# Two head-wise attentions: the second batch's heads share the slots in which the first batch drains

## The chip, the cores and the metric

The kernel runs on all 8 cores of one Trainium2 chip. Each core works on 2 of the 16 batches and on nothing of the others. The time is the device time of the slowest core, in microseconds, and lower is better.

## What is computed

Four cross-attention blocks follow each other on `x` (16 x 256 x 512, float32) with a context `ctx_2048` of the same shape.

```python
x = L0(x, ctx)   # 16-head attention, q from x, k and v from layernorm(ctx); x + tanh(gate) * (o @ Wo.T)
x = L1(x, ctx)   # one-head attention of width 512, x + alpha * (...)
x = L2(x, ctx)   # RWKV block: time mix (a scan over 256 steps), then channel mix
x = L3(x, ctx)   # 16-head attention, q from layernorm(x), k and v from ctx; then layernorm and MLP 512-2048-512
```

The two head-wise attentions, L0 and L3, have this core (L0; L3 has biases and other inputs):

```python
Q, K, V = [t.reshape(B, T, 16, 32).transpose(0, 2, 1, 3) for t in (x @ Wq.T, a @ Wk.T, a @ Wv.T)]
attn = softmax(where(mask, einsum('bhtd,bhsd->bhts', Q, K) * 32 ** -0.5, -inf))
out = einsum('bhts,bhsd->bhtd', attn, V)     # 16 heads of 32
```

## The kernel before

The program is one chain of stages, separated by barriers of all engines: attention A (L0), `wide_attention` (L1), `time_mix` and `channel_mix` (L2), attention E (L3), and `mlp` (the rest of L3). Float32 products that need full precision are done in three products of a high and a low part, each of a type that TensorE takes at full rate: `product` (L168 on) issues hi*hi, hi*lo and lo*hi. A high part is a copy that rounds, made by ScalarE; the low part is the difference, made by VectorE or GpSimd. `Split` (L237 on) holds this for weights: `high` is ScalarE's copy of a weight of 128 x 2048 (L260), `low` VectorE's subtraction, `low_on_pool` GpSimd's (L266).

**The attention** (`attention`, L368 on) works on two batches. The order of its work on each engine is written out by hand, as turns of 20 slots (`TURNS`, `SLOTS = H + 4`). Every engine's program is a loop over turns `c` and slots `s` in which it issues what is due there, so each engine runs its own instructions in this order and waits on semaphores for the others.
- Turn 0 makes Q, K and V of batch 0 (`front`, in A `opening`). Turn 1 makes those of batch 1, in slots 0 to 17, beside the heads of batch 0. Turn 2 has the heads of batch 1, beside the out-projection of batch 0 (`out_part`, TensorE in slots 4 to 7, VectorE's eviction in 7 and 9). Turn 3 has the out-projection of batch 1.
- A head goes through the slots like this. TensorE makes the scores of two heads in every even slot (`scores`, L483). VectorE adds the mask and takes the extreme of the row (`softmax`, L792). ScalarE takes the exp with its sum (`exp`, L666). Two slots later (`LAG = 2`) TensorE transposes the probabilities (`transpose_p`, L499) into the single bank `tb`, from which VectorE (even heads, L802) or ScalarE (odd heads, L676) copies them; the next transpose waits for that copy. After every fourth head TensorE multiplies with V (`values`, L524). The reciprocals of the sums are computed for half the heads at a time and spread over 512 columns by a VectorE copy (`reciprocal`, L909 and L913), transposed (`spread_sums`, L509), copied by ScalarE (`copy_spread`, L683) and multiplied into the result (`normalize`, L920). ScalarE and VectorE then make the high and low part for the out-projection (L750, L890).
- So heads 0 to 15 take slots 0 to 15, and slots 16 to 19 of each turn finish heads 14 and 15, the second half's sums and the last values product. Batch 1's head 0 begins in slot 0 of turn 2.

**Beside turns 2 and 3** runs the start of the next stage, by an object with one method per engine that is called with the number of the slot counted from the start of turn 2, 0 to 39 (`ahead`).
- In A it is `Fold`: four weights of the next stage are fetched by SyncE when the last Q, K and V products are done, split into parts (high in slots 3, 5, 7, 9 on ScalarE, low there on GpSimd), and multiplied into two 512 x 512 products. These are eight blocks on TensorE in slots 8 to 15, each evicted one slot later.
- In E it is `MlpFront`. Six MLP weights are fetched in the same place. `HIGH_AT = {4: 0, 7: 1, 10: 2, 13: 3, 17: 4}` gives the slot of each weight's high part (ScalarE) and low part (GpSimd). The layer norm of batch 0's result has its statistics on VectorE in slot 9 with the root on GpSimd, the application on VectorE in slot 10 (L305), the transposes, scaling and parts in slots 11 and 12 (L1845, L1851, L1855). Eight up-projections follow on TensorE from slot 14 on, evicted one slot later (L1905), and GELU from slot 24 on. Both stages reuse the banks of the out-projection.

The root of a layer norm is two small instructions on GpSimd (L297, L299), for which VectorE waits before it applies the norm (`norm_apply`, L301 to L306). GpSimd works through its queue in order; in E this queue also has the additions of a bias row to `X` (L957) in slots 2 and 4 of turns 2 and 3.

## Time and profile before

| what | us |
|---|---|
| time of the kernel before, median of 2 runs | 691.27 |
| the two runs | 690.2 and 692.35 |
| the profiled execution, its own time | 693.35 |
| its span on the slowest core (6) | 691.6 |
| spans of the 8 cores | 665.8 to 691.6 |
| TensorE busy | 596.4, 86% of the span |
| VectorE busy | 381.6, 55% |
| ScalarE busy | 262.5, 38% |
| GpSimd busy | 153.3, 22% |

The rows and the page are of core 6. Times in a row are microseconds from the start of the span, unless they are marked ns. PE is TensorE, PEld its weight load, DVE VectorE, ACT ScalarE, POOL GpSimd and SP SyncE. The time of the execution is 1.75 us more than its span. Attention A takes the span's part from about 10 to 148 us, attention E from about 458 to 613, and the MLP what follows. Turn 2 begins at 80 in A and at 538 in E.

### The profile page before, as it was taken

The numbers are of one execution on the slowest core, as the hardware profiler recorded it, in microseconds if no ns is written. First come the engines' busy times: TensorE is split into PE (matmuls) and PEld (weight loads), VectorE is DVE, ScalarE is ACT, GpSimd is POOL, SyncE is SP. The second block draws the span as 40 slices with busy tenths as digits, with TensorE's granted clock in tenths as the row PEclk, the third lists the DMA queues.
The fourth block names the chain that finished last, engine by engine and source line by source line (L and its number), as shares of the span: only waits on it lengthen the run. The fifth ranks groups of instructions, "written<-read, shape, count | busy, mean of one in ns | idle before, by whom it ended". The sixth has DMA issues, their size and how long they took to land. (4 is left out here: it accounts for less than half of the span.)

```text
span 691.6 us, 9071 instructions; the slowest of 8 cores (665.8 to 691.6 us)
## 1 busy us (share of the span) xinstructions
PE 596.4 (86%) x3417; PEld 458.0 (66%) x3417; DVE 381.6 (55%) x768; ACT 262.5 (38%) x611; POOL 153.3 (22%) x92
## 2 busy tenths in 40 slices
PE   4879899879989997999964669997989778988997
PEld 4777577668857685566732246547867557967996
DVE  3765645422444267978989774655566463156111
ACT  2647585413120211122214031324385675348221
POOL 1000064011000112765655420000100252411000
PEclk9999989989865687677985759997999896999999
DMA  8600340008200254334567602501000820040000
GB/s 247 186 2 1 109 136 1 1 30 233 95 2 0 73 126 108 90 94 126 123 151 206 185 1 89 185 0 65 1 1 1 253 113 2 1 115 23 32 1 30
DMA packets 31227, 56.02 MB, mean 81 GB/s; under 512 B 5888, under 2 KB 10608, under 8 KB 31184
## 3 DMA queue, kind: packets, MB, share of 16 engines
q1 hardware_dynamic: 30032, 54.40, 28.1%
q10 hardware_dynamic: 1152, 1.05, 0.6%
q8 instruction: 27, 0.44, 0.2%
q14 instruction: 16, 0.13, 0.1%
HBM read 53.35 MB, written 2.10 MB: 80 GB/s over the span
## 5 line engine op out<-in xcount | busy, mean ns | idle before, releaser
L1110 POOL TENSOR_TENSOR weights_raw<-C_S,C_rT 128x1024 f32<-128x1024 f32 x31 | 66.4, 2142 | 58.9 <-DVE C_K L1581 56.7
L266 POOL TENSOR_TENSOR weights_lo<-weights_raw,weights_lo 128x2048 fp32r<-128x2048 f32 x6 | 27.5, 4578 | 127.3 <-ACT weights_lo L260 127.3
L1165 PE MATMUL vbank<-C_mix,weights_raw 128*128 128x256 f32 x192 | 55.7, 457 | 0.0
L1165 PEld LDWEIGHTS vbank<-C_mix,weights_raw 128*128 128x128 f32 x192 | 44.1, 234 | 11.4 <-issue 3.4
L173 PE MATMUL bank<-E_sides_lo,weights_lo 128*128 128x256 f32 x312 | 44.0, 302 | 3.1 <-PEq L277 1.9
L173 PEld LDWEIGHTS bank<-E_sides_lo,weights_lo 128*128 128x128 f32 x312 | 41.8, 208 | 5.3 <-issue 3.9
L666 ACT ACTIVATE A_late_raw<-A_late_raw,A_smin 128x256 f32<-128x256 f32 x64 | 32.0, 502 | 31.0 <-DVE A_smin L792 30.8
L1571 DVE TENSOR_TENSOR weights_raw<-weights_raw,vbank 128x1024 f32<-128x1024 f32 x32 | 38.8, 1211 | 4.2 <-DMA weights_raw<-act_vT 4.0
L1272 PE MATMUL bank<-weights_raw,C_gather 128*32 128x256 f32 x256 | 25.2, 483 | 17.7 <-POOL weights_raw L1110 11.9
L666 ACT ACTIVATE E_late_raw<-E_late_raw,E_smin 128x256 f32<-128x256 f32 x64 | 31.9, 502 | 20.6 <-DVE E_smin L792 20.4
L1591 DVE TENSOR_TENSOR_SCAN C_S<-bank,C_K 128x512 f32<-128x512 f32 x32 | 38.8, 1214 | 1.4 <-ACT bank L1353 1.4
L792 DVE CUSTOM_DVE_ANT_0 A_late_raw<-vbank,A_late_raw 128x256 f32<-128x256 f32 x64 | 24.3, 419 | 27.3 <-PE vbank L483 27.2
L792 DVE CUSTOM_DVE_ANT_0 E_late_raw<-vbank,E_late_raw 128x256 f32<-128x256 f32 x64 | 24.3, 419 | 22.3 <-PE vbank L483 22.3
L499 PE MATMUL bank<-ident,E_late_raw 128*128 128x128 f32 x128 | 22.5, 304 | 10.4 <-ACT E_late_raw L676 4.5
L2503 DVE TENSOR_TENSOR F_hp_lo<-F_h,F_hp_hi 128x512 fp32r<-128x512 f32 x16 | 12.0, 759 | 34.2 <-ACT F_hp_hi L2489 34.2
L1507 DVE SCALAR_TENSOR_TENSOR C_mix<-vbank,vectors,C_sx 128x256 f32<-128x256 f32 x32 | 13.8, 477 | 25.3 <-PE vbank L1177 25.0
L499 PE MATMUL bank<-ident,A_late_raw 128*128 128x128 f32 x128 | 21.1, 290 | 6.9 <-DVE A_late_raw L802 3.5
L173 PE MATMUL bank<-A_sides_lo,weights_lo 128*128 128x256 f32 (+1 forms) x132 | 24.9, 343 | 2.4 <-DVE A_V L868 2.4
L1272 PEld LDWEIGHTS bank<-weights_raw,C_gather 128*32 128x32 f32 x256 | 6.5, 122 | 30.6 <-issue 14.9
L499 PEld LDWEIGHTS bank<-ident,E_late_raw 128*128 128x128 f32 x128 | 15.4, 153 | 16.7 <-ACT E_late_raw L666 8.9
L1581 DVE TENSOR_TENSOR C_K<-weights_raw 128x508 f32<-128x508 f32 x32 | 24.6, 767 | 0.0
L173 PEld LDWEIGHTS bank<-A_sides_lo,weights_lo 128*128 128x128 f32 x132 | 20.3, 203 | 4.7 <-issue 3.0
(365 smaller groups left out, 1412.4 us busy)
## 6 DMA issues: line engine op xcount, KB each, us to landing
weights_raw<-act_vT SPq DMA_DIRECT2D x32, 512.0 KB
weights_raw<-in_L_xattn_fc_w SPq DMA_DIRECT2D x3, 1024.0 KB, 10.2
E_late_raw<-in_L_xattn_proj_w SPq DMA_DIRECT2D x2, 1024.0 KB, 9.4
Z_raw<-in_xT SPq DMA_DIRECT2D x2, 512.0 KB, 11.9
A_raw<-in_ctx SPq DMA_DIRECT2D x2, 512.0 KB, 8.6
A_late_raw<-in_L_WqT SPq DMA_DIRECT2D x4, 256.0 KB, 7.3
A_late_raw<-in_L_WkT SPq DMA_DIRECT2D x2, 512.0 KB, 9.6
A_late_raw<-in_L_WvT SPq DMA_DIRECT2D x2, 512.0 KB, 11.3
```

The lines of the kernel that those rows point to most:

```text
L173: ins = PE.matmul(out, lhs[x], rhs[y], start=first and i == 0 and j == 0, stop=last and i == n - 1 and j == 2)
L266: POOL.tensor_tensor(self.pairs[i][1], self.raws[i], self.pairs[i][0].bitcast(F32), ALU.subtract).then_inc(*self.lo.inc())
L499: ins = PE.transpose(tb[:, kt * T + t * P:kt * T + (t + 1) * P], sm[h % NS][:, t, kt * P:(kt + 1) * P], ident[:, :])
L666: ins = ACTE.activation(sm[h % NS][:, t, :], sm[h % NS][:, t, :], ACT.Exp, scale=-1.0, bias=smin_t[:, t, h:h + 1], accum_out=ssum[:, t, h: ...
L792: DVE.tensor_tensor_reduce(out=sm[h % NS][:, t, :], in0=sb[h % NS][:, t * T:(t + 1) * T], in1=mb[b % 2][:, :], scale=1.0, scalar=FMAX, op0 ...
L1110: engine.tensor_tensor(Vk[N % NV][:, :, :].rearrange("p j (t e) -> p j t e", e=2), Sx[N % NX][:, :, :, None].broadcast_to([P, JQ, TP, 2]), ...
L1165: ins = PE.matmul(bank[:, c * T:(c + 1) * T], w[:, k, m * P:(m + 1) * P], xT[:, k, :], start=k == 0, stop=k == KC - 1)
L1272: ins = PE.matmul(YB[32 * j:32 * (j + 1), G % 2 * T:(G % 2 + 1) * T], gather[:, q, :], Vk[N % NV][:, j, :], start=q == 0, stop=q == QN - 1)
L1507: ins = DVE.scalar_tensor_tensor(mf[i % 3][:, m, :], bank[c2][:, c * T:(c + 1) * T], stack[:, KC * f + m:KC * f + m + 1], sx[:, m, :], ALU ...
L1571: DVE.tensor_tensor(Vk[N % NV][:, :, :], Vk[N % NV][:, :, :], kb[g // 2][:, None, g % 2 * T:(g % 2 + 1) * T].broadcast_to([P, JQ, T]), ALU ...
L1581: DVE.tensor_tensor(Kp[N % NX][:, :, 1:TP], v[:, :, 0:T - 2:2], v[:, :, 1:T - 2:2], ALU.add).then_inc(*paired_dve.inc())
L1591: DVE.tensor_tensor_scan(Sx[N % NX][:, :, :].rearrange("p j t -> p (j t)"), WB[:, :], Kp[N % NX][:, :, :].rearrange("p j t -> p (j t)"), 0 ...
```

## The change

Batch 1's heads are laid 16 slots behind batch 0's, so that its heads 0 to 3 run in slots 16 to 19 of turn 1, and turn 2 keeps only 16 slots. All work that goes by heads (scores, softmax, exp, transposes, copies, values, sums, normalisation) asks `own_slots` which batch and which of its 20 slots a slot holds. In a shared slot batch 0's part comes first within each kind of work. The count for `ahead` goes on without a gap, so that turn 3 now begins with its slot 16. The first half of the sums is now waited for by its own signal (`rsum`) before batch 1 writes over it. The eviction of the out-projection on VectorE goes from slots 7 and 9 to 6 and 8.

In E the MLP's start is moved by one or two slots, and the high parts of weights 1, 2 and 3 are made by GpSimd, right ahead of their low parts (`both_on_pool`). The wait on `self.lo(2)` ahead of weight 3 is tied to `XPOSE_AT + 2` and moves with it from slot 13 to 12.

```diff
+            def both_on_pool(self, i):
+
+                POOL.wait_ge(*self.fetched[i](1))
+                POOL.tensor_copy(self.pairs[i][0], self.raws[i]).then_inc(*self.hi_pool.inc())
+                POOL.wait_ge(*self.hi_pool(self.hi_pool.n))
+                POOL.tensor_tensor(self.pairs[i][1], self.raws[i], self.pairs[i][0].bitcast(F32), ALU.subtract).then_inc(*self.lo.inc())
+
             def low_on_pool(self, i):
 
-                POOL.wait_ge(*self.hi(self.lo.n + 1))
+                POOL.wait_ge(*self.hi(self.lo.n + 1 - self.hi_pool.n))
...
                 TURNS, SLOTS = range(B + 2), H + 4
+
+                def slots(c):
+
+                    return range(SLOTS if c < 2 or c == B + 1 else H)
+
+                def past_turn_1(c, s):
+
+                    return H * (c - 2) + s
+
+                def own_slots(c, s):
+
+                    at = SLOTS * c + s if c < 2 else 2 * SLOTS + H * (c - 2) + s
+                    return [(b, at - SLOTS - H * b) for b in range(B) if 0 <= at - SLOTS - H * b < SLOTS]
...
                     for c in TURNS:
-                        for s in range(SLOTS):
-                            heads = 0 <= c - 1 < B
-                            if heads and s - LAG in (SPREAD_AT, H):
-                                spread_sums(c - 1, (s - LAG) // H)
-                            if heads and s < H and s % HP == 0:
-                                scores(c - 1, s // HP)
-                            if heads and LAG <= s < H + LAG:
-                                transpose_p(c - 1, s - LAG)
+                        for s in slots(c):
+                            for b, n in own_slots(c, s):
+                                if n - LAG in (SPREAD_AT, H):
+                                    spread_sums(b, (n - LAG) // H)
+                            for b, n in own_slots(c, s):
+                                if n < H and n % HP == 0:
+                                    scores(b, n // HP)
+                            for b, n in own_slots(c, s):
+                                if LAG <= n < H + LAG:
+                                    transpose_p(b, n - LAG)
...
                             if c >= B:
-                                ahead.pe(s + SLOTS * (c - B))
+                                ahead.pe(past_turn_1(c, s))
...
-                        if h == 0 and b:
-                            ACTE.wait_ge(*rsum(2 * b))
+                        if h % HALF == 0 and b:
+                            ACTE.wait_ge(*rsum(2 * b - 1 + h // HALF))
...
-                        elif s in (7, 9):
+                        elif s in (6, 8):
                             t = s // 2 - 3
                             DVE.wait_ge(*om(2 * o + t + 1))
...
-            HIGH_AT = {4: 0, 7: 1, 10: 2, 13: 3, 17: 4}
-            STATS_AT, APPLY_AT, XPOSE_AT, UP_AT, NU = 9, 10, 11, 14, NI // 2
+            HIGH_AT, ON_POOL = {4: 0, 7: 1, 9: 2, 12: 3, 17: 4}, (1, 2, 3)
+            STATS_AT, APPLY_AT, XPOSE_AT, UP_AT, NU = 8, 9, 10, 12, NI // 2
...
-                if s in self.HIGH_AT:
+                if s in self.HIGH_AT and self.HIGH_AT[s] not in self.ON_POOL:
                     self.split.high(self.HIGH_AT[s])
...
                 if s in self.HIGH_AT:
                     if s == self.XPOSE_AT + 2:
                         POOL.wait_ge(*self.lo(2))
-                    self.split.low_on_pool(self.HIGH_AT[s])
+                    if self.HIGH_AT[s] in self.ON_POOL:
+                        self.split.both_on_pool(self.HIGH_AT[s])
+                    else:
+                        self.split.low_on_pool(self.HIGH_AT[s])
```

The loops of ScalarE, VectorE and GpSimd change as TensorE's does.

## Rows read from the trace of the kernel before

**Rows 1.** Spans and clock of the cores: the slowest.
```profile
core 6: 691.6 us, clock 0.859
```

**Rows 2.** Busy time by windows of core 6; PEclk is the granted clock, 1.00 is 2.4 GHz.
```profile
core 6: us, PE busy (x) PEld busy (x) DVE busy (x) ACT busy (x) POOL busy (x), PEclk, DMA share, GB/s
76.40:89.40 13.00, 8.48 (x84) 6.36 (x82) 8.08 (x28) 7.77 (x22) 0.00 (x0) 0.90 0.72 201
89.40:101.50 12.10, 12.10 (x79) 8.93 (x77) 4.10 (x15) 9.67 (x21) 9.19 (x2) 0.83 0.41 134
...
133.20:139.90 6.70, 2.83 (x29) 1.58 (x27) 3.86 (x7) 2.94 (x5) 0.00 (x0) 1.00 0.01 2
533.70:546.70 13.00, 8.47 (x83) 6.31 (x82) 8.08 (x28) 7.72 (x25) 0.00 (x0) 0.90 0.69 191
546.70:558.90 12.20, 12.20 (x79) 9.01 (x77) 4.04 (x15) 7.92 (x18) 4.57 (x1) 0.82 0.95 311
558.90:580.40 21.50, 15.18 (x111) 10.29 (x109) 15.06 (x48) 16.51 (x42) 11.08 (x5) 0.71 0.01 3
580.40:595.40 15.00, 15.00 (x133) 14.25 (x129) 1.28 (x3) 6.21 (x12) 4.74 (x2) 0.96 0.00 1
...
82.00:86.00 4.00, 1.47 (x17) 1.05 (x14) 3.80 (x15) 3.18 (x12) 0.00 (x0) 1.00 0.99 305
86.00:90.00 4.00, 2.79 (x21) 2.26 (x20) 2.55 (x11) 4.00 (x10) 0.00 (x0) 0.60 0.99 237
```

**Rows 3.** Timeline of TensorE in A: start, length, what [idle before, releaser].
```profile
79.58 0.63 PE L509 MATMUL bank<-ident,A_late_raw 128*128 128x128 f32 x4 [0.78 <-ACT A_late_raw L676]
...
83.83 0.66 PE L499 MATMUL bank<-ident,A_late_raw 128*128 128x128 f32 x4 [1.36 <-ACT A_late_raw L666]
85.66 0.63 PE L499 MATMUL bank<-ident,A_late_raw 128*128 128x128 f32 x4 [1.17 <-DVE A_late_raw L802]
...
88.64 1.08 PE L499 MATMUL bank<-ident,A_late_raw 128*128 128x128 f32 x4 [1.21 <-ACT A_late_raw L676]
...
139.95 7.37 PE L173 MATMUL bank<-weights_lo,A_late_lo 128*128 128x512 f32 x24 [2.27 <-DVE A_late_lo L890]
```

**Rows 4.** The same of E: two even transposes with no filler between.
```profile
558.87 0.66 PE L499 MATMUL bank<-ident,E_late_raw 128*128 128x128 f32 x4
...
562.45 0.63 PE L499 MATMUL bank<-ident,E_late_raw 128*128 128x128 f32 x4 [0.41 <-ACT E_late_raw L676]
```

**Rows 5.** Groups of instructions by form: busy us, mean ns, idle before.
```profile
L666 ACT ACTIVATE E_late_raw<-E_late_raw,E_smin 128x256 f32<-128x256 f32 x64 | 31.9, 502 | 20.6 <-DVE E_smin L792 20.4
L676 ACT ACTIVATE E_late_raw<-bank 128x512 f32<-128x512 f32 x16 | 9.4, 588 | 11.3 <-PE bank L499 11.3
...
L802 DVE COPY E_late_raw<-bank 128x512 f32<-128x512 f32 x16 | 11.0, 688 | 13.2 <-PE bank L499 13.2
```

**Rows 6.** VectorE: two instructions beside a GpSimd one, and E's spread copies.
```profile
110.62 2.10 DVE L913 COPY A_late_raw<-A_rsum 128x512 f32<-128x512 f32 x1
...
569.58 2.06 DVE L1855 TENSOR_TENSOR E_sides_lo<-E_sides_raw,E_sides_lo 128x512 fp32r<-128x512 f32 x1 [2.86 <-ACT E_sides_lo L1851]
...
L913 DVE COPY E_late_raw<-E_rsum 128x512 f32<-128x512 f32 x4 | 1.7, 427 | 0.1
```

**Rows 7.** GpSimd: a low part in E, and groups of one-input and no-input instructions.
```profile
559.16 4.56 POOL L266 TENSOR_TENSOR weights_lo<-weights_raw,weights_lo 128x2048 fp32r<-128x2048 f32 x1 [5.87 <-ACT weights_lo L260]
...
L144 POOL TENSOR_SCALAR_AFFINE_SELECT ident<-ident 128x128 f32<-128x128 f32 x1 | 0.3, 293 | 0.2 <-POOL ident L142 0.2
L142 POOL MEMSET ident<- 128x128 f32 x1 | 0.2, 205 | 0.3 <-POOLq L2669 0.3
...
L2669 POOL MEMSET const-bfloat16-1.0<- 128x1 bf16 x1 | 0.1, 102 | 0.0
```

**Rows 8.** Time mix: an apply (L305) beside a GpSimd instruction, and one alone.
```profile
399.96 2.13 POOL L1110 TENSOR_TENSOR weights_raw<-C_S,C_rT 128x1024 f32<-128x1024 f32 x1
...
400.03 2.80 DVE L305 TENSOR_SCALAR C_xn<-X,C_agg,C_rstd 128x512 f32<-128x512 f32 x2 [0.91 <-POOL C_rstd L299]
434.56 1.00 DVE L305 TENSOR_SCALAR C_xn<-X,C_agg,C_rstd 128x512 f32<-128x512 f32 x2 [1.21 <-POOL C_rstd L299]
```

More of the change, by code:

```diff
@@ L649, in pe_program @@
                                 out_part(c - 2, s)
-                            if heads and s >= HG + LAG and (s - HG - LAG) % HG == 0:
-                                values(c - 1, (s - HG - LAG) // HG)
+                            for b, n in own_slots(c, s):
+                                if n >= HG + LAG and (n - HG - LAG) % HG == 0:
+                                    values(b, (n - HG - LAG) // HG)
                             if c >= B:
-                                ahead.pe(s + SLOTS * (c - B))
+                                ahead.pe(past_turn_1(c, s))
                 def act_program():
@@ L752, in act_program @@
                     for c in TURNS:
-                        for s in range(SLOTS):
-                            heads = 0 <= c - 1 < B
-                            if heads and s - LAG in (SPREAD_AT, H):
-                                copy_spread(c - 1, (s - LAG) // H)
+                        for s in slots(c):
+                            for b, n in own_slots(c, s):
+                                if n - LAG in (SPREAD_AT, H):
+                                    copy_spread(b, (n - LAG) // H)
                             if first and c == 1 and s == 4:
@@ L759, in act_program @@
                                 ACTE.activation(tg[:, :], gate[:, :], ACT.Tanh).then_inc(*ready.inc())
-                            if heads and s < H:
-                                exp(c - 1, s)
-                            if heads and LAG <= s < H + LAG and (s - LAG) % 2:
-                                copy_pT(c - 1, s - LAG)
+                            for b, n in own_slots(c, s):
+                                if n < H:
+                                    exp(b, n)
+                            for b, n in own_slots(c, s):
+                                if LAG <= n < H + LAG and (n - LAG) % 2:
+                                    copy_pT(b, n - LAG)
                             if first and c == 0:
@@ L776, in act_program @@
                             if c >= B:
-                                ahead.act(s + SLOTS * (c - B))
+                                ahead.act(past_turn_1(c, s))
                 def dve_program():
@@ L922, in dve_program @@
                     for c in TURNS:
[L923 to L932 removed]
+                        for s in slots(c):
+                            for b, n in own_slots(c, s):
+                                if n < H:
+                                    softmax(b, n)
+                            for b, n in own_slots(c, s):
+                                if LAG <= n < H + LAG and (n - LAG) % 2 == 0:
+                                    copy_pT(b, n - LAG)
+                            for b, n in own_slots(c, s):
+                                if n in (HALF + 2, H + 1):
+                                    reciprocal(b, n // H)
+                                if n == SPREAD_AT + LAG + 1:
+                                    normalize(b, 0)
                             if c >= 2 and s == 0:
@@ L952, in pool_program @@
                     for c in TURNS:
-                        for s in range(SLOTS):
+                        for s in slots(c):
                             if c >= 2 and not first and s in (2, 4):
@@ L960, in pool_program @@
                             if c >= B:
-                                ahead.pool(s + SLOTS * (c - B))
+                                ahead.pool(past_turn_1(c, s))
                 sp_program()
```

15 lines of the change are left out of this document (3 added, 12 removed).

## The prediction

> **What bounds the kernel now.** I read first the spans by core, then the page's slices, then windows over the two attention stages, then TensorE's timeline there, and last the rows of GpSimd and VectorE side by side. Core 6 is the slowest, 691.6 us; its granted TensorE clock is 0.859 over the span [rows 1]. The change edits all cores alike, so I take what core 6 gains as the gain of the metric.
>
> TensorE is busy 86% of the span. In the two stages that the change edits it is the engine to watch, because one order of slots is written out for it and the next stage starts when it is done. The windows cut the attentions A and E at the places where the schedule changes [rows 2]. The reader is to see two kinds of rows: those where busy equals the length (a filler product in every slot: 89.4 to 101.5, 580.4 to 595.4), and those with holes. A's have 13.0 - 8.48 = 4.5 us of idle from slot 16 of turn 1 to the first out-projection, and 6.7 - 2.83 = 3.9 us at the end: 8.4. E's have 13.0 - 8.47 = 4.5 and 21.5 - 15.18 = 6.3: 10.8. Each hole is followed by a row of low granted clock: 0.90 and 0.83 in A, 0.90, 0.82 and 0.71 in E, which are stretches at 1.2 in place of 2.4 GHz. A's 12.1 us at 0.83 do 2.1 us less work than at 1.0; with the scores and transposes ahead of them I count 2.7 us lost in A. E has 12.2 x 0.18 = 2.2, with those ahead of it 2.4, and 21.5 x 0.29 = 6.2, of which I count 5.5 as the busy part: 7.9. What the change can win is in these four numbers: 8.4 + 2.7 in A, 10.8 + 7.9 in E.
>
> Why the holes are there is in TensorE's timeline [rows 3]: with batch 0 draining, a transpose waits for the copy of the one before (0.78 us), then batch 1's first transposes wait for their exp (1.36), VectorE's copy (1.17) and ScalarE's copy (1.21). The same chain drains batch 1, and 2.27 us pass from the last values product to the out-projection, over the chain normalise, high part, low part; that leaves 3.87 - 2.27 = 1.6 for the waits of batch 1's transposes 14 and 15 and its last spread.
>
> **The slots.** Batch 1's head n now shares a slot with batch 0's head n + 16, so slots 16 to 19 of turn 1 carry both. Turn 2 has 16 slots with heads 4 to 19 of batch 1. The fillers keep their slots of turn 2, so they meet heads four later: the out-projection of batch 0 stands beside heads 8 to 11 (before: 4 to 7), A's eight fold products beside 12 to 19 (before 8 to 15), E's eight up-projections beside 16 to 19 and the first four slots of turn 3. No instruction of TensorE goes or comes. Heads 4 to 7 lose their filler and run at the pace of the chain alone.
>
> That pace has a row. Between two even transposes with nothing beside them, 558.87 and 562.45, pass 3.58 us [rows 4]: transpose 0.66, VectorE's copy 0.69, softmax 0.42, two exps of 0.49, ScalarE's copy 0.60, and hand-overs [rows 5]. In heads 4 to 7 VectorE also has the normalisation of batch 0 or a low part in that chain (0.69 each, part of it beside other work), so I take 3.9 us a pair; TensorE has 1.7 to 2.7 us of work in it.
>
> **A after.** Laid out slot by slot from 76.4 us: scores of batch 1 (0.9) go before transpose 14, transpose 15 follows the V product, the spread transpose waits 1.2 us for ScalarE's copy (which stands behind exp 1 now), and then one wait of about 1.0 us stands ahead of each of transposes 1 or 2, 3, 4 and 6 (0.65, 1.05, 1.15, 1.05 by the layout). From there on TensorE is full: fillers cover transposes 14 and 15, so the 1.6 us are gone. The 2.27 us stay and become about 2.5, since ScalarE's eviction of fold product 7 (0.6) now stands ahead of the high parts in its order. Sum of idle: 1.2 + 3.9 + 2.5 + 0.4 of small gaps = 8.0, against 8.4. What is won is the clock: in the sparsest 4.5 us of the new stretch TensorE's records cover 2.2 us, a half. Before, it fell to 0.60 in the window behind one with 1.47 busy of 4.00, and did not fall in the window from 133.2 with 2.83 busy of 6.7 [rows 2]. So I take it as staying at 2.4 GHz: 2.7 us saved. A: 8.0 - 8.4 - 2.7 = -3.1.
> The weights of the fold are as they were by ScalarE and GpSimd, and just in time: low part 1 ends near 104.8 by the layout, product 0 wants it at 105.4. The copy that spreads the reciprocals (0.43 [rows 6]) comes at slot 6, under a GpSimd instruction. One row shows what that does: at 110.62 it took 2.10. It would then hold the spread transpose by up to 1.7 us; I count 0.7. A: -2.4, bounds -5 (nothing held, less idle than laid out) and +0.5 (the clock falls, and held).
>
> **E after.** The same overlap up to slot 8: idle 5.1 against 4.5, and the clock stays up through the out-projection: 2.4 us saved. Then heads 12 to 15 have no filler, and statistics, root, apply and transposes of the MLP's first input start beside them. Before this took 21.5 us for heads 8 to 15; now only four heads are left, but two chains are longer.
> ScalarE loses three high parts of 1.90 us. It has slack there, so that alone is worth nothing. GpSimd gets them: its queue is now low part 0 (4.56), copy and low part 1, root (0.9 from statistics to apply [rows 8]), copy and low part 2, copy and low part 3. The trace has no copy of a tile by it. Bounds by its rows: a memset of 128 columns takes 0.205 and of one column 0.102, 0.8 ns per column, so 1.7 us for 2048; the two-input subtraction takes 4.56; a one-input select lies between, (0.293 - 0.102)/127 = 1.5 ns, 3.1 us [rows 7]. A copy computes nothing and is nearest to the memset: I take 2.0. By the Trainium skill (GPSIMD Engine Reference, "Elementwise — side-by-side cycle accounting") such a body costs 1.03 cycles per element at 1.2 GHz, an estimate of 1.8 us; by it the sum would be 0.2 us less.
> Low part 0 starts at 554, low part 1 ends near 565.3. By the layout scores 12 end at 563.0, VectorE's softmax 12, copy 10 and eviction of X at 565.1 and the statistics at 566.7, so the root is not held: rstd at 567.8. Then GpSimd goes straight on with copy 2, and VectorE's apply (two instructions) meets it. Rows of the time mix show the same meeting: an apply at 400.03, right behind a root and beside a GpSimd instruction of 2.13, took 2.80 for the pair, which with nothing beside it takes 1.00 [rows 8]. So the pair waits out the copy and ends near 570.7. The next transpose waits 2.8 us, because the head's softmax and copies queue behind the apply on VectorE. The low part of aT (0.69) meets subtraction 2, as one did before at 569.58 (2.06) [rows 6], to about 574.5, and everything of head 15 queues behind it. Up-projection 0 starts near 579.5 in place of 580.4, and behind it is all that was there (four up-products to go with two transposes, spread and values, then four, then the out-projection), with the last clock fall shorter. E's idle by the layout: 5.1 + 12.1 = 17.2 and about 1.6 of clock, together 18.8, against 10.8 + 7.9 = 18.7. E: 0, bounds -4 (VectorE gets in first each time) and +7 (the third rival).
> Copy 3 waits for aT's low parts (the wait that stood at slot 13 moves to 12), ends with its low part by about 586 and is wanted by up-product 6 near 599: hidden by 13 us. High part 4 on ScalarE moves behind up-product 4, about 596; low part and bias addition on GpSimd end by 605, wanted at 608. The evictions of X one slot earlier (6 and 8) cost nothing: VectorE has idle there. SyncE's six fetches wait for the last V product and start 0.9 us later; the weights lie ready well before the slots that read them.
>
> **Sum.** The profiled execution took 693.35 us, 1.75 outside its span. 693.35 - 2.4 - 0 = 690.95. It lies 2.1 above the median of the runs, 691.27; less 2.4 that is 688.8.
>
> **Rivals.** (1) VectorE's and GpSimd's meetings go well, that is, VectorE gets in between copy and subtraction for both applies and the low parts, and A's spread copy is not held: E -2.5 to -4, A -3 to -4, about 684.5. For it: E's four spread copies took 0.43 each, none was held [rows 6]. Against it: GpSimd has little idle from 554 to 586 now, where it sat 5.87 us idle before low part 1 [rows 7].
> (2) No change: the clock falls in heads 4 to 7 after all, which gives back 2.4 to 2.7 in A or in E, the rest being as forecast: 691.3. For it: the layout there has half the activity of the old stretch with filler. Against it: the window from 133.2.
> (3) Slower: GpSimd's longer queue holds the apply. Place: VectorE's wait for rstd and the two applies in turn 2, slot 9. If the second apply doesn't get in between copy and subtraction 2, it waits 4.56 more, of which 3.6 reach up-product 0, as the low part no longer waits by itself; that alone gives 692. If the copy takes 4.6 too, low part 1 ends at 568, the root 1.1 later, and the pair ends at 578: E +7, 695.5 with A as forecast. It turns into a loss from a copy of some 3 us. By the Trainium skill (GPSIMD Engine Reference, "Key points") GpSimd shares SBUF interfaces with VectorE where VectorE has two SBUF inputs or a 2-port mode, and the trace agrees: 2.06 for 0.69 and 2.10 for 0.43, both beside a GpSimd instruction.
>
> **How the numbers follow.** Forecast 0.45 (own range 686.5 to 690.5), (1) 0.2, (2) 0.15, (3) 0.2. The range from 683 to 695 leaves out about 1 in 10 on each side together with what spreads over runs (690.2 to 692.35). Two per cent, about what a measurement of this kernel can tell from no change, is 13.8 us; no case reaches 677.4 or 705.1, so faster 0.02, same 0.96, slower 0.02.
>
> **What would show it.** A: no wait of TensorE at transposes 14 and 15 of batch 1, granted clock 1.0 through the out-projection, last product of A 2 to 3 us earlier. E: four waits of about 1 us, then one near 2.8 ahead of transpose 12 and one over 3 ahead of 14; a GpSimd copy of 2.0; applies of over 1 us; up-product 0 at the old time. The forecast is wrong if the copy takes over 3 us, if the second apply takes over 4, or if the clock falls in turn 2's first slots.

## The result and the profile after

The changed kernel takes 702.15 us (median of 27 runs), the kernel before 691.01 (26 runs beside it). The ratio is 1.0131, with a 95% interval of 1.0074 to 1.0188: of 691 us that is 9.1 us more, 5.1 to 13.0 (the medians of all runs are 11.1 apart). The forecast was 688.8, 2.4 us less than before, with a range up to 695. By the bound of 2% the result is no change, by its own interval it is a loss.

In some executions of either kernel some cores show a lower granted clock than the others and take longer, so the ratio leaves out the executions most affected, and the stages are read from cores whose clock over the span was above 0.883 (called the clean cores below). Of a run two things are given. One is the mean span of its clean cores over all executions, with a 95% interval that counts every core singly. The other is two stage lengths, from the stage's first exponential to the start of its last addition to X, as a mean over the clean cores of the profiled execution. For the kernel before, the span is that of its runs beside the experiments, where it came to 668.1 to 668.5 each time. The changed kernel was not run again beside them; where a run is compared with its 677.0, that steadiness is relied on. The profiled execution took 713.09 us; its slowest core, 6, is not clean, core 4 is:

```profile
core 4: 677.4 us, clock 0.901
...
core 6: 711.4 us, clock 0.827
```

| | clean cores, us | A, us | E, us |
|---|---|---|---|
| before | 668.4 ± 0.5 | 107.6 | 115.9 |
| after | 677.0 ± 0.8 | 112.4 | 121.0 |

Clean cores of one execution differ by up to about 3 us in A and 2 in E, so a stage mean is good to about 1 us (an estimate from that spread). A and E are 9.9 us longer together; the stages between them (329.4 before, 326.2 after) and the last one (74.5, 74.7) are no longer than they were. So the loss is in the two attentions, about half in each. Windows over A and E of core 4, first of the kernel before:

```profile
37.30:144.20 106.90, 96.64 (x720) 75.27 (x718) 55.35 (x182) 62.97 (x175) 18.42 (x4) 0.95 0.12 40
472.60:588.50 115.90, 102.38 (x828) 84.12 (x826) 53.77 (x183) 71.44 (x190) 26.25 (x9) 0.91 0.16 55
```

and of the changed kernel, with the stretch behind the out-projection in A, the stretch of E that answers to the window 558.9:580.4 in [rows 2], and the one that answers to the first windows of A there (columns as in [rows 2]: length, TensorE busy, weight load, VectorE, ScalarE, GpSimd, granted clock, DMA share):

```profile
38.50:151.50 113.00, 99.59 (x719) 77.19 (x718) 57.65 (x180) 62.68 (x175) 18.30 (x4) 0.92 0.12 38
479.50:599.60 120.10, 102.24 (x828) 83.17 (x826) 63.85 (x183) 66.32 (x187) 32.59 (x12) 0.90 0.16 53
105.00:120.80 15.80, 11.62 (x48) 9.23 (x48) 6.18 (x17) 8.68 (x18) 5.87 (x3) 0.68 0.01 2
550.70:571.20 20.50, 11.23 (x55) 8.48 (x56) 13.85 (x24) 7.30 (x20) 11.42 (x6) 0.50 0.00 1
74.50:87.00 12.50, 11.40 (x92) 8.08 (x88) 5.68 (x22) 7.20 (x23) 0.00 (x0) 0.86 0.43 117
```

TensorE runs the same products. In A it is idle for 13.4 us instead of 10.3 and busy 3.0 us longer for the same work, at a lower clock; in E it is idle for 17.9 us instead of 13.5. VectorE's busy time rises by 2.3 us in A and by 10.1 in E, though it has no work that it did not have before. That is the column to follow. The timelines of the engines of core 4 in A, put together by time, around the spread copy that answers to the first row of [rows 6]:

```profile
97.01 9.14 POOL L274 TENSOR_TENSOR weights_lo<-weights_raw,weights_lo 128x2048 fp32r<-128x2048 f32 x2 [65.20 <-ACT weights_lo L261]
...
101.64 4.79 DVE L940 COPY A_late_raw<-A_rsum 128x512 f32<-128x512 f32 x1
...
107.01 0.41 DVE L819 CUSTOM_DVE_ANT_0 A_late_raw<-vbank,A_late_raw 128x256 f32<-128x256 f32 x1
...
107.46 0.51 ACT L691 ACTIVATE A_late_raw<-A_late_raw,A_smin 128x256 f32<-128x256 f32 x1 [5.30 <-DVE A_smin L819]
...
108.46 0.57 ACT L701 ACTIVATE A_late_raw<-bank 128x512 f32<-128x512 f32 x1
...
109.18 1.09 PE L531 MATMUL bank<-ident,A_late_raw 128*128 128x128 f32 x4 [4.23 <-ACT A_late_raw L701]
...
112.54 5.15 PE L173 MATMUL bank<-weights_lo 128*128 128x512 f32 x12
```

The first row is GpSimd's low parts 0 and 1, the second of which begins at about 101.6 (97.01 and half of 9.14). VectorE's spread copy comes to its turn at 101.64 and ends at 106.43, 0.3 us after that low part. Behind it in VectorE's order stand an eviction of the out-projection (0.74) and the softmax of head 11, behind that on ScalarE its exponential (5.30 us idle), and behind that the copy of head 9, which releases the spread transpose. TensorE is idle for 4.23 us, and what follows runs at half clock: fold product 0 takes 5.15 us for 12 matmuls, the other products of its form 3.0. The same in E, which answers to [rows 4, 7, 8]:

```profile
551.50 0.72 POOL L307 TENSOR_TENSOR F_rstd<-F_rstd,mhalf 128x2 f32<-128x2 f32 x1
...
552.18 1.89 POOL L267 CAST weights_lo<-weights_raw 128x2048 fp32r<-128x2048 f32 x1
552.34 6.65 DVE L313 TENSOR_SCALAR E_raw<-X,F_agg,F_rstd 128x512 f32<-128x512 f32 x2
...
553.23 1.09 PE L521 MATMUL bank<-ident,E_late_raw 128*128 128x128 f32 x4 [2.58 <-ACT E_late_raw L701]
554.15 4.57 POOL L269 TENSOR_TENSOR weights_lo<-weights_raw,weights_lo 128x2048 fp32r<-128x2048 f32 x1
...
559.14 1.09 PE L208 MATMUL bank<-ident,E_raw 128*128 128x128 f32 x4 [2.96 <-DVE E_raw L313]
...
564.84 1.09 PE L521 MATMUL bank<-ident,E_late_raw 128*128 128x128 f32 x4 [2.47 <-ACT E_late_raw L701]
...
567.04 4.93 PE L173 MATMUL bank<-E_sides_lo,weights_lo 128*128 128x256 f32 x24 [1.11 <-DVE E_sides_lo L1884]
```

Two applies that take 1.00 us alone take 6.65: they begin beside GpSimd's copy of weight 2 and end at 558.99, 0.3 us after the subtraction that follows it. One by one, the first took 2.00 and ended after the copy; the second came at 554.27, 0.12 us behind the subtraction, and took 4.73. Up-product 0 starts 87.5 us after the stage's first exponential; in the kernel before it did after 83.8 (556.35 less 472.6 on core 4). For 20.5 us around it the granted clock is 0.50.

By the Trainium skill (SBUF — State Buffer, "Who interferes with whom") of a VectorE instruction in a 2-port mode and a GpSimd instruction the one that issues first has the shared ports to its end, and the other waits all that time. The trace agrees: 0.43 became 4.79 beside a subtraction of 4.57, and the two applies met a GpSimd instruction each, 1.89 and 4.57, and took 2.00 and 4.73.

### The profile page after: what moved, and what is told of

Its sections match the earlier page's. It is cut to its first block and busy times, and to the rows that moved or that the text cites. A ratio compares the mean times of both kernels' runs of the same rounds, so it can differ in the third digit from the quotient of the medians.

```text
span 711.4 us, 9073 instructions; the slowest of 8 cores (670.5 to 711.4 us)
## 1 busy us (share of the span) xinstructions
PE 611.1 (86%) x3417; PEld 468.4 (66%) x3417; DVE 393.1 (55%) x768; ACT 257.4 (36%) x608; POOL 159.4 (22%) x95
## 5 line engine op out<-in xcount | busy, mean ns | idle before, releaser
L274 POOL TENSOR_TENSOR weights_lo<-weights_raw,weights_lo 128x2048 fp32r<-128x2048 f32 x4 | 18.2, 4573 | 138.0 <-ACT weights_lo L261 138.0
L521 PE MATMUL bank<-ident,A_late_raw 128*128 128x128 f32 x128 | 24.3, 323 | 3.3 <-DVE A_late_raw L829 2.1
```

The source lines that it names most:

```text
L274: POOL.tensor_tensor(self.pairs[i][1], self.raws[i], self.pairs[i][0].bitcast(F32), ALU.subtract).then_inc(*self.lo.inc())
L521: ins = PE.transpose(tb[:, kt * T + t * P:kt * T + (t + 1) * P], sm[h % NS][:, t, kt * P:(kt + 1) * P], ident[:, :])
```

## The experiments

Theory H: the loss is these two holds, each with the queue behind it. Its rivals are given with each run. "Changed" is the changed kernel; a diff is against it unless another base is named. Ratios are to the kernel before, beside which each was run.

### One stage at a time

The new order in the first attention alone, the last with the order, the slots and ScalarE's high parts of before:

```diff
+                OVERLAP = first
-                    return range(SLOTS if c < 2 or c == B + 1 else H)
+                    return range(SLOTS if c < 2 or c == B + 1 or not OVERLAP else H)
...
+                    if not OVERLAP:
+                        return [(c - 1, s)] if 0 <= c - 1 < B else []
...
-            HIGH_AT, ON_POOL = {4: 0, 7: 1, 9: 2, 12: 3, 17: 4}, (1, 2, 3)
-            STATS_AT, APPLY_AT, XPOSE_AT, UP_AT, NU = 8, 9, 10, 12, NI // 2
+            HIGH_AT, ON_POOL = {4: 0, 7: 1, 10: 2, 13: 3, 17: 4}, ()
+            STATS_AT, APPLY_AT, XPOSE_AT, UP_AT, NU = 9, 10, 11, 14, NI // 2
```

> The new order of heads in the first attention alone; the last attention and the three weights' high parts are the kernel before's. On the undisturbed cores the first attention went from 107 us to 111-114 us (first exponential to last output addition) and the last from 116 to 120-122. Theory H (two VectorE instructions, each held behind a pair of GpSimd passes, cost each stage its time): each stage is slower by itself, so this is 4 to 6 us slower than the kernel before, with the first attention at 111-114 and the last at 116. Rival M (a loss that only comes with both, such as the disturbed clock of one die from having more columns per microsecond): less than 1 us slower than before. Rival E (the loss is the last attention's, and the longer first one only looks so on the profiled execution): within 1 us of before, first attention at 107-109.

The other run has `OVERLAP = not first` and the last stage's constants of the change.

> The new order and the three high parts on GpSimd in the last attention alone; the first is the kernel before's. Theory H: 4 to 5 us slower than the kernel before, last attention at 120-122 us, first at 107; together with the run that changes only the first this makes up the 9 us of the whole. Rival M: less than 1 us slower. Rival A (all of the loss is the first attention's, and the later stage's length is covered): within 1 us of before.

Measured: first alone 672.8 ± 1.0 on the clean cores (+4.4), A 112.5, E 116.6; last alone 674.0 ± 1.0 (+5.6), A 108.4, E 120.8. Each stage loses by itself, and the two make up the whole (10.0 for 8.6, each difference uncertain by 1 to 1.5). The rivals that put all of it in one stage, or need both changes, are out.

### The first attention: who holds the spread copy

Two cures for one suspected cause. In one the copy moves to ScalarE:

```diff
+                    def spread_copy(b, c2):
...
+                        ACTE.activation(spread.rearrange("p t (h d) -> p t h d", d=HD),
+                                        rsum_t[:, :, mine, None].broadcast_to([P, NT, HALF, HD]), ACT.Copy).then_inc(*spread_out.inc())
...
+                                if n in (HALF + 3, H + 2):
+                                    spread_copy(b, n // H)
...
-                        DVE.tensor_copy(spread.rearrange("p t (h d) -> p t h d", d=HD),
-                                        rsum_t[:, :, mine, None].broadcast_to([P, NT, HALF, HD])).then_inc(*spread_out.inc())
```

> The changed kernel with the copy that spreads the reciprocal sums done by ScalarE instead of VectorE, all eight of them. In the changed kernel the copy at 101.6 us took 4.79 us on VectorE instead of 0.43, with softmax, exponential, ScalarE's copy and the spread transpose queued behind it, and the clock at half for 10.2 us after it. Theory H: the first attention comes to 107-109 us instead of 111-114 and the kernel is 3.5 to 6 us faster than the changed one; ScalarE pays up to 1.2 us for each copy beside work it has anyway, at most 1 us of it on the path. Rival R (new order and clock): the copy runs at its own length, but TensorE waits for the exponentials as long, and the clock falls all the same: at most 1.5 us comes back. Rival S (ScalarE is the engine that sets the pace of the heads, so four more copies per attention cost): no faster, or up to 3 us slower.

In the other it stays where it is, and GpSimd starts its second low part after it:

```diff
+                            if first and past_turn_1(c, s) == 5:
+                                POOL.wait_ge(*spread_out(3))
                             if c >= B:
                                 ahead.pool(past_turn_1(c, s))
```

> The changed kernel, in which GpSimd starts its second low part of the first attention only after VectorE has made the spread copy (which stays on VectorE). Theory H (the copy was held behind GpSimd's two low parts, and the queue behind it and the low clock followed from that): the copy takes 0.4 to 2 us again instead of 4.79, the first attention comes to 105-109 us instead of 111-114, as with the copy on ScalarE, and the undisturbed cores to 672-673.5 (677.0 in the changed kernel). Rival T (what helped in the run with the copy on ScalarE was a shorter queue on VectorE, not GpSimd): the first attention stays at 111 or more. Rival G (the low part is now late for fold product 0): TensorE waits for GpSimd there, 109-111.

Measured: on ScalarE, 672.8 ± 1.4, A 108.1, E 120.5. With the wait, 671.7 ± 1.1 (ratio 1.0092, 1.0062 to 1.0121), A 106.4, E 120.6. The timeline with the wait, core 5:

```profile
94.17 4.63 POOL L274 TENSOR_TENSOR weights_lo<-weights_raw,weights_lo 128x2048 fp32r<-128x2048 f32 x1 [62.97 <-ACT weights_lo L261]
...
98.80 0.43 DVE L940 COPY A_late_raw<-A_rsum 128x512 f32<-128x512 f32 x1
...
99.30 9.17 POOL L274 TENSOR_TENSOR weights_lo<-weights_raw,weights_lo 128x2048 fp32r<-128x2048 f32 x2 [0.50 <-DVE A_late_raw L940]
...
101.98 0.63 PE L531 MATMUL bank<-ident,A_late_raw 128*128 128x128 f32 x4
...
104.26 0.63 PE L521 MATMUL bank<-ident,A_late_raw 128*128 128x128 f32 x4 [0.75 <-ACT A_late_raw L708]
104.64 3.02 PE L173 MATMUL bank<-weights_lo 128*128 128x512 f32 x12
```

GpSimd waits 0.50 us, the copy takes 0.43 again, the spread transpose has no wait, and fold product 0 begins 66.7 us after the first exponential (104.64 less 37.90) where it began at 74.0 in the changed kernel, and takes 3.02. A hold of 4.36 us had cost 6 us of the stage: 4.23 of waiting ahead of the spread transpose, and by the lower clock 2.1 on fold product 0 alone (5.15 for 3.02). This run changes only when GpSimd begins. So a shorter queue on VectorE is not needed for the cure, and the new order does harm here only by bringing the two instructions together.

The gain of the order itself, with the last attention of before:

> The new order in the first attention alone, with GpSimd waiting for the spread copy; the last attention as in the kernel before. The run with both holds removed had the first attention at 104-108 us against 107-109 before. If that gain of 1 to 2.5 us is the new order's own: the undisturbed cores at 666-667.5 against 668.4, ratio 0.997-0.999: faster than both kernels, though by less than 2%. If it came from the copy on ScalarE: 668-669.5.

> The new order in the first attention alone, with all spread copies on ScalarE; the last attention otherwise as in the kernel before. First attention at 104-107 us as in the run with both holds removed; the last attention's own copy was 0.43 us on VectorE and is about 0.6 us on ScalarE, so it stays at 115.5-116.5. Undisturbed cores at 666-667.5, as in the run beside it.

> Control: the kernel before with all spread copies on ScalarE. There one copy of the first attention was held 2.10 us at 110.62 (0.43 alone) and one of the last 2.06. If the copy on ScalarE has a worth of its own, it shows here: up to 1.7 us in each stage, undisturbed cores at 666-667. Theory H says that these two copies held up nothing on TensorE's path for more than a microsecond: 667.5-669, the same as the kernel before (668.4).

Measured: with GpSimd's wait 667.0 ± 0.7 beside 668.1 ± 0.5, ratio 1.0000 (0.9976 to 1.0024), A 106.0, E 116.4. With the copies on ScalarE 668.1 ± 0.7, ratio 0.9999 (0.9973 to 1.0025), A 106.7, E 117.9. The kernel before with the copies on ScalarE 671.7 ± 0.9, ratio 1.0057 (1.0034 to 1.0079), A 108.5, E 117.3. Once nothing is held, the new order takes some 1.6 us off the first attention (106.0 against 107.6; against the 108.4 of the run with the last stage alone changed it is 2.4); on the whole time that is too little to show. The last two expectations were missed. The copy on ScalarE, which looked like a cure, is a cost by itself: against the kernel before (A 107.6, E 115.9) the control is 0.9 us longer in A and 1.4 in E, and the run with the new order in the first attention has E at 117.9 where GpSimd's wait leaves it at 116.4. The control loses 3.6 us in all; where the other 1.3 are, no stage shows.

### The last attention

GpSimd waits until VectorE has applied the LayerNorm:

```diff
+                    if s == self.APPLY_AT:
+                        POOL.wait_ge(*self.nrm(NT))
                     if self.HIGH_AT[s] in self.ON_POOL:
                         self.split.both_on_pool(self.HIGH_AT[s])
```

> The changed kernel, in which GpSimd starts on the last stage's weight 2 only after VectorE has applied the LayerNorm of the rows (one wait more on GpSimd). In the changed kernel the pair of applies took 6.65 us where one alone takes 1.00, ended after GpSimd's low part, and TensorE waited 3.0 us for it, then 2.5 and 1.1 more. Theory H: the pair takes 2.0 to 2.5 us, the transposes behind it start about 4 us sooner, the last attention comes to 116-117.5 us, and the kernel is 3.5 to 5 us faster than the changed one (ratio to the kernel before about 1.006 instead of 1.013). Rival R (the new order is what costs, as batch 1's heads have too little beside them and the clock falls to half for 20.5 us): the pair goes fast, TensorE waits as long for something else, and at most 1.5 us comes back. Rival G (GpSimd's queue is now the bound, and parts 2 and 3 come later): TensorE waits for a low part, and it is no faster than the changed kernel.

Measured: 674.9 ± 1.0, E 118.6 (ratio 1.0124, 0.9851 to 1.0397: the interval holds both no loss and all of it). The timeline of core 1:

```profile
549.54 0.99 DVE L313 TENSOR_SCALAR E_raw<-X,F_agg,F_rstd 128x512 f32<-128x512 f32 x2
...
550.60 1.89 POOL L267 CAST weights_lo<-weights_raw 128x2048 fp32r<-128x2048 f32 x1 [1.19 <-DVE E_raw L313]
...
556.25 1.38 DVE L1884 TENSOR_TENSOR E_sides_lo<-E_sides_raw,E_sides_lo 128x512 fp32r<-128x512 f32 x1 [4.00 <-ACT E_sides_lo L1880]
...
559.73 1.08 PE L521 MATMUL bank<-ident,E_late_raw 128*128 128x128 f32 x4 [4.22 <-ACT E_late_raw L701]
```

The applies take 0.99, GpSimd pays 1.19 us of waiting, and half of the stage's loss is back: 2.1 to 2.4 us, where theory H had said 3.5 to 5. The other half has another cause, and it is in these rows: VectorE now stands 4.00 us idle at the low part of the rows (the MLP front's), waiting for ScalarE's high part, and the softmax of head 15 is behind it; TensorE waits 4.22 us for the copy that this queue holds up. In the changed kernel, where TensorE had already waited 2.96 us for the held applies, the same wait was 2.47.

> The changed kernel with both edits: the spread copy on ScalarE, and GpSimd waiting for the apply before weight 2. Alone they gave back 4.3 and 2.1 us of the span of the undisturbed cores (677.0 in the changed kernel, 668.4 in the kernel before). If the two holds are separate costs: 670.5 on the undisturbed cores, 2 us above the kernel before, first attention at 106-110 us, last at 117.5-119. If they overlap (one stall hiding the other): 672 or more.

> The changed kernel with the high parts of weights 1 to 3 back on ScalarE. Theory H (VectorE's apply is held behind GpSimd's copy and subtraction that now stand together): ScalarE's copy comes first and GpSimd's low part 2 still begins near the apply, so the hold is shorter by the 1.9 us copy but not gone; the last attention comes to 118-120 us and the undisturbed cores to 675-676 (677.0 in the changed kernel). Rival Q (ScalarE's queue was the reason the three parts went to GpSimd: its 1.9 us copies now stand ahead of exponentials 13 to 15): the exponentials come later and the stage stays at 120-122 or grows.

> The changed kernel with the MLP front at the slots it had before (statistics 9, apply 10, transposes 11; up-products 13, one earlier than before) and all high parts on ScalarE: of the last stage only the order of the heads is new. Theory L: the transposes then fall behind head 15's softmax, so nothing of the head's chain is queued behind the rows' low part; the last attention comes to 116-119 us, the undisturbed cores to 673-675. Rival O (the overlapped order itself costs: batch 1's last heads have nothing beside them but their own chain): 120 us or more, whatever stands in the slots.

Measured: both holds removed (copy on ScalarE, wait for the apply) 669.9 ± 0.9, ratio 1.0051 (1.0018 to 1.0084), A 105.5, E 118.3: the two are separate costs. High parts on ScalarE (`ON_POOL = ()`), 676.1 ± 1.0, ratio 1.0165 (1.0117 to 1.0213), A 112.8, E 119.4. Slots of before (`HIGH_AT` 4, 7, 10, 13, 17, `ON_POOL = ()`, statistics, apply, transposes and up-products from 9, 10, 11 and 13, the last one earlier than before), 673.8 ± 1.0, ratio 1.0105 (1.0055 to 1.0156), A 112.1, E 117.4. The expectation for the high parts was wrong in its reason: there the applies took 1.00 us, not held at all, since GpSimd waited for ScalarE's high part of weight 2 and began only after them; and the stage still kept about 3 us of its loss. So taking the copies off GpSimd removes the hold and leaves the rest; how much of the rest is the queue behind the rows' low part and how much rival Q (ScalarE's own copies ahead of its exponentials) this run does not separate. With the rows' chain one slot later most of the loss is gone, in the same new order of heads: the order by itself is not what costs.

The second cause by itself, first on top of the run with both holds removed (that base has the spread copies on ScalarE):

```diff
-                if s in (self.XPOSE_AT, self.XPOSE_AT + 1):
-                    self.low(0, s - self.XPOSE_AT)
+                if s in (self.XPOSE_AT + 1, self.XPOSE_AT + 2):
+                    self.low(0, s - self.XPOSE_AT - 1)
```

> The run with both holds removed, in which VectorE forms the two low parts of the rows one slot later, so behind the softmax of head 15 instead of ahead of it. In the run with only the apply freed, VectorE stood 4.0 us idle at that low part (waiting for ScalarE's high part), with softmax 15, its exponential, ScalarE's copy and the transposes (4.22 us idle of TensorE) behind it. Theory L (this queueing is what is left of the last attention's loss): 3 to 4 us less in the last attention, 115-116 us, and the undisturbed cores 2.5 to 4 below the run with both holds removed. Rival P (the high part on ScalarE stands ahead of exponential 15 all the same, and the up-product then waits for the low parts): at most 1 us.

Measured: 668.6 ± 1.0, ratio 1.0021 (0.9990 to 1.0052), E 117.4, on four cores 116.0 to 116.1. The expectation had 3 to 4 us less in the stage by theory L and at most 1 by rival P; it is 0.9 less (118.3 to 117.4), and 1.3 on the span for 2.5 to 4. So theory L has the direction, and the size is nearer to rival P's. Then the same steps one by one, with both waits on GpSimd and the spread copies back on VectorE:

> The changed kernel with two waits on GpSimd and nothing else: for the spread copy in the first attention, for the apply in the last. If the two holds are separate: first attention 105-107 us, last 117.4-119.3, undisturbed cores at 669.5-670.5 (kernel before 668.1, changed kernel 677.0).

> The run with two waits, in which VectorE also forms the rows' low parts behind the softmax of head 15. Theory L (VectorE's idle wait at that low part held the softmax): last attention at 115-117 us, undisturbed cores at 667-668.5. Rival P (ScalarE's scale and high part stand ahead of exponential 15 all the same): at least 117, undisturbed cores less than 1 us under the run with two waits.

> As the run before it, and ScalarE's scale and high part of the rows one slot later too, behind exponential 15. Rival P: exponential 15 runs at once, TensorE's idle time ahead of the transposes of head 14 (1.9 to 4.2 us) goes, and the last attention is 1 to 3 us shorter than in the run with the low parts alone moved. Against it (theory U): the up-products wait for scale, high and low parts, which now come later by about the same time; the last attention is then the same or up to 1.5 us longer.

| | clean cores, us | ratio (95%) | A, us | E, us |
|---|---|---|---|---|
| two waits on GpSimd | 668.9 ± 0.9 | 1.0018 (0.9978 to 1.0058) | 105.7 | 118.2 |
| and low parts one slot later | 666.4 ± 0.7 | 0.9960 (0.9925 to 0.9996) | 105.9 | 117.0 |
| and scale and high part later | 667.7 ± 0.8 | 0.9991 (0.9964 to 1.0019) | 106.0 | 116.3 |

The kernel before had 668.5 ± 0.5 beside them. The same place with the low parts later (core 1), and with scale and high part later too (core 0):

```profile
548.28 0.41 DVE L819 CUSTOM_DVE_ANT_0 E_late_raw<-vbank,E_late_raw 128x256 f32<-128x256 f32 x1
...
552.18 0.49 ACT L691 ACTIVATE E_late_raw<-E_late_raw,E_smin 128x256 f32<-128x256 f32 x1
552.30 1.88 DVE L1886 TENSOR_TENSOR E_sides_lo<-E_sides_raw,E_sides_lo 128x512 fp32r<-128x512 f32 x1 [3.26 <-ACT E_sides_lo L1882]
...
553.88 0.63 PE L521 MATMUL bank<-ident,E_late_raw 128*128 128x128 f32 x4 [2.19 <-ACT E_late_raw L701]
...
556.08 5.41 PE L173 MATMUL bank<-E_sides_lo,weights_lo 128*128 128x256 f32 x24 [1.58 <-DVE E_sides_lo L1886]
```

```profile
548.85 0.63 PE L521 MATMUL bank<-ident,E_late_raw 128*128 128x128 f32 x4 [0.34 <-ACT E_late_raw L701]
...
552.63 5.49 PE L173 MATMUL bank<-E_sides_lo,weights_lo 128*128 128x256 f32 x24 [3.15 <-DVE E_sides_lo L1886]
```

With the low parts later, softmax 15 runs at 548.28, ahead of the wait, and TensorE's 4.22 us become 2.19; its exponential still stands behind ScalarE's high part (552.18), as rival P said. With that moved too, this wait is 0.34, and the up-product's grows from 1.58 to 3.15, as theory U said. The stage is 0.7 us shorter on the mean, between what the two expected. The wait changes its place, and the whole kernel gains nothing that can be told from chance.

In the means over the cores E's loss of 5.1 us (115.9 to 121.0) is so made up: 2.4 the held applies, 1.2 the low parts ahead of the softmax, 0.7 the scale and high part ahead of the exponential, and 0.8 not placed. The clean cores of one execution fall into groups almost 2 us apart (with the low parts later, 116.1 to 116.3 on five cores and 118.1 to 118.2 on three), so the two smaller steps are less sure than the first. On the cores of the shorter group alone E is 120.1 in the changed kernel, 117.4 to 117.7 with the two waits, 116.1 to 116.3 with the low parts later and 115.8 to 116.2 with scale and high part later, against 115.9 before: the first two steps stand, the third does not.

The run with the low parts later is 0.4% faster than the kernel before (0.04 to 0.75%) and faster than the changed kernel. That interval only just leaves out 0, and the two runs nearest to it (1.0021 with the spread copies on ScalarE, 0.9991 with scale and high part later) include it, so a gain over the kernel before is likely and small, not shown.

## Why the prediction was wrong

**Where to look, and the pace.** The loss came in the two stages named and nowhere else. The waits of about 1 us ahead of batch 1's transposes were there (0.98, 1.01 and 0.94 in A), transposes 14 and 15 of A had none, the GpSimd copy took 1.89 to 2.11 for the 2.0 taken, the root was not held, and the gap ahead of A's last products was 2.61 for "about 2.5".

**The step that failed in A: "I count 0.7".** The meeting was foreseen, and its price taken from one row, the copy that took 2.10 [rows 6]. That copy came in late in a GpSimd instruction. On core 4 of the kernel before:

```profile
104.76 4.60 POOL L266 TENSOR_TENSOR A_sides_lo<-A_sides_raw,A_sides_lo 128x2048 fp32r<-128x2048 f32 x1 [1.45 <-ACT A_sides_lo L260]
...
107.53 2.10 DVE L913 COPY A_late_raw<-A_rsum 128x512 f32<-128x512 f32 x1
```

The copy begins 2.8 us into an instruction of 4.60; its surplus is what happened to be left of that one, not a bound. The bound was the whole of the instruction it meets, 4.56 [rows 7], and the layout itself had low part 1 end at 104.8, so from the copy's slot on nearly all of it was still to come. Measured: held 4.36 us, and 6.0 us on the stage (112.4 against 106.4 with GpSimd's wait), since an eviction, a softmax, an exponential and a copy queue behind it and the clock falls.

Without the hold the layout was good in its times: fold product 0 at 66.7 us after the first exponential, 66.8 by the layout (105.4 less 38.6). The stage is then 1.2 to 1.9 us shorter than before, for a forecast of 3.1. The forecast had 2.7 of these from the clock and 0.4 from less idle time. For the clock, the heads without a filler kept 1.00 as forecast (87:101 on core 4, so not rival 2 in A), but ahead of them, where the batches share slots, it still fell: the window 74.5:87 has 0.86, so 1.75 us are lost there. In the 23.7 us of the stage around that place the clock was 0.86 on core 4 of the kernel before (73.3:97) and is 0.93 in the changed one (74.5:98.2), so about half of the saving came. Over the whole stage the clean cores' mean clock is 0.95 in the kernel before and in the run with GpSimd's wait, and TensorE is idle 1.3 us less and busy as long (96.9 and 97.1): the gain that is left is in idle time, and not in the clock from which the prediction had it.

**The step that failed in E: "so the pair waits out the copy".** The pair also waited out the subtraction: 6.65 us. That is the third rival's first half, "if the second apply doesn't get in between copy and subtraction 2, it waits 4.56 more", with 692 as its time: E up by 3.6, measured 4.4 to 5.1 (121.0 against the 116.6 and 115.9 that E takes with the old order). It had a chance of 0.2, which was too low as the layout stood: nothing in GpSimd's order makes it wait between the copy and the subtraction, and here the second apply came 0.12 us after it. With the hold away 2.4 us come back, half of the stage's loss. The queue behind the rows' low part was in the layout, as the wait of "over 3 ahead of 14"; it measures 4.22 with the hold away, and moving the low parts gives back 1.2 us.

**The term that failed in E: "about 1.6 of clock".** The forecast let idle time grow by 6.4 us (10.8 to 17.2) and paid for it with 6.3 us of clock (7.9 to 1.6). Measured on core 4, idle time grew by 4.3 (13.5 to 17.9), hold included, and TensorE's busy time, in which the clock's saving would show, went from 102.38 to 102.24. So the idle time was not priced too low; the saving of clock failed to come. Around the applies the granted clock was 0.50 for 20.5 us with 11.23 of it busy, up to 5.6 us instead of 1.6. The run with two waits on GpSimd, core 7, A and E:

```profile
38.10:143.20 105.10, 95.74 (x720) 73.87 (x718) 53.46 (x180) 62.51 (x175) 18.36 (x4) 0.97 0.13 41
467.20:584.60 117.40, 100.57 (x828) 82.36 (x827) 59.65 (x183) 66.49 (x187) 32.62 (x12) 0.94 0.15 55
```

In the 28 us of E that begin 64 us after its first exponential the clock is 0.76 in the kernel before (536.6:564.6, core 4), 0.63 in the changed one (543.5:571.5, core 4) and 0.82 here (531.2:559.2), and TensorE's busy time of the stage is 100.57. So the hold turned a saving into a loss, but without it the saving is 1.8 us of busy time and not 6.3. Why the clock stays low for the rest, no run shows.

**The sum.** Forecast -2.4 and 0; measured +4.8 and +5.1 by the stages (8.6 in all on the spans, 9.1 by the ratio). With the two holds and the low parts' queue taken away the two stages together are 0.6 us shorter than before (A 105.9 for 107.6, E 117.0 for 115.9), and the spans of the clean cores 2.1 ± 0.9. That the second number is near the forecast is in part luck: the two stages that the change touches show 0.6 of it, and the clock saving on which both sums rest came to half or less. What holds of the prediction is the order of work slot by slot, and a gain of 1 to 2 us in A.

## What to carry to other kernels

When work moves to GpSimd, or VectorE's order moves against it, list which VectorE instructions with inputs in SBUF now fall inside a GpSimd instruction, and price each with the full length of what it meets (of every GpSimd instruction in a row, if nothing makes GpSimd wait between them) plus everything that stands behind it in its queue, not with the surplus of one earlier meeting. A wait on the engine that has slack (here two on GpSimd, 0.50 and 1.19 us) can be cheaper than moving the work. A clock that is to rise is a term like any other: read it in the same place before and after, beside TensorE's busy time. When one stall goes and half the expected time comes back, look for the wait that the stall had been hiding, in the same rows.

## What the runs showed that was not expected

- Of VectorE's instructions beside a GpSimd one, the ones with an input in PSUM kept their length (softmax 0.41 and 0.42, pT copy 0.69 at 100.76, all beside a subtraction), the spread copy and the applies with all inputs in SBUF did not.
- GpSimd's copy of 128x2048 to fp32r takes 1.89 us, the same as ScalarE's 1.90, while its subtraction of that size takes 4.57.
- The cores of one execution fall into two groups with the same code: in the run with GpSimd's wait for the apply E takes 117.4 us on cores 1, 3 and 5 and 119.0 to 119.3 on the others. They differ in where the clock's stretches fall; that this is the cause was not tried.
